# Eight-layer attention/FFN kernel on eight cores: value projection once per sequence, copied to padded rows; value bias moved into the output bias; first attention units reordered

## The chip, the cores and the metric

The kernel runs on one Trainium2 chip, the same program on all 8 cores, each with 4 of the 32 sequences. The cores exchange nothing. The metric is the device time in microseconds of the slowest core, the median over the runs.

## The reference, cut to what matters

The whole is eight residual layers: x = x + f(layernorm(x)), with f an attention over the context (layers 0, 2, 4, 6) or a feed-forward (1, 3, 5, 7). x is 32 sequences of 128 tokens of width 128; the context has 77 keys per sequence. Layers 0 and 2 are 16-head attentions, and the change touches these two alone:

```
q = (LN(x) @ Wq.T + bq)   -> 16 heads of 8
k = (ctx   @ Wk.T + bk)   -> 16 heads of 8
v = (ctx   @ Wv.T + bv)   -> 16 heads of 8
weights = softmax(q k^T / sqrt(8))       (layer 2: clipped and masked before)
out = (weights @ v) @ Wo.T + bo
```

As the weights of a head sum to 1, the value bias bv adds the constant bv @ Wo.T to every row of the output.

## The kernel before, in words

Five engine programs (SP for most loads, PE = TensorE, ACT = ScalarE, DVE = VectorE, POOL = GpSimd) run a list of phases, each in its own order, tied by semaphores. The phases are Start (loads, constants, first layer norm), x0 (layer 0), the tree FFN, x1 (layer 2), a mixture of experts, slot attention, a gated FFN, a plain attention and a last FFN. Everything stays in SBUF; weights come in once, in packs ("first" and "rest" for x0, "x1" for layer 2). A core works on its sequences in two pairs g = 0, 1.

**Start.** SP issues x of pair 0, ctxT, "rest", x of pair 1, then all later packs (lines 335 to 350). ACT issues "first" (identity, w_q, w_k, biases; line 362). PE runs 44 dummy matmuls on a zero tile (`keep_clock`, lines 225 to 231, called at line 356), and behind them in its queue stands the first transpose. DVE zeroes the padded values of layer 0 and writes their ones (lines 419, 424), takes the statistics of pair 0 (lines 243 to 252), POOL raises the variance to the power -1/2 (line 258), DVE normalises (line 266).

**Head attention** (`HeadsAttention`, from line 549). Heads go in quads. Scores of a unit (sequence j, half of the heads; 8 units per layer) are two matmuls (line 603, each two instructions in the trace, x4 for a unit). DVE takes the maximum and subtracts it (lines 632, 634), ACT exponentiates (797), PE transposes the powers in two groups of three 128-row chunks (721, tiles written to banks 4 and 5), ACT copies them out (805), PE multiplies by the padded values (735; the ones column gives the denominators), ACT takes the sums (813) and DVE divides (850, 853). The loop in `tensor` writes the order out by hand: unit i is transposed, unit i + 2 is scored, unit i is summed. Work for the next phase (`aside`) stands inside it; for layer 0 the aside makes the keys and values of layer 2.

**Padded values** (`HeadsContext`). The keys of each head are padded from 77 to SPAN = 96 rows, and four heads are laid one below the other over three chunks of 128 rows. ctxT therefore stands twice in a row (shape 128 x 4 x 2 x 96), and for each chunk c a window of 128 columns of it is multiplied with w_v for each sequence (`make_v`, line 461: 4 matmuls, 8 instructions, per chunk), so that the values come out in padded order. `take_v` (line 475, DVE) adds the bias and writes the pieces, 2 + 2 + 3 instructions for the three chunks. In layer 0 all of this is in the prologue of x0; that of layer 2 stands in units 2, 3 and 4 of x0.

**Prologue of x0.** PE: transpose pair 0 (line 275), keys (430), queries of pair 0 (589), 4 dummy matmuls, values chunk 0, scores of units 0 and 1, transpose pair 1, values chunk 1, queries of pair 1, values chunk 2. ACT: copy xnT, keys, queries (673), xnT of pair 1, queries of pair 1, exponentials of unit 0. DVE: queries (683), statistics of pair 1, a cast of the identity (867), softmax(0), normalise pair 1, take_v(0), queries of pair 1, softmax(1), take_v(1), take_v(2), softmax(2). POOL: `own` for sequence 0 (line 446: keys masked to one head slot), the power for pair 1 (258), `own` for sequences 1 to 3, the zeros and ones of layer 2's padded values (419, 424), two more memsets (1184, 1187), the output bias added to x (699).

Of the kernel before, what the change touches and what calls it, by code (L numbers as in the profile page):

```python
# [28 lines left out]
PAIR = 2  # L29
# [119 lines left out]
HEADS_REST = [("w_v", 128, (DIM,)), ("w_o", 128, (DIM,)), ("b_v", 128, (DIM,)), ("b_o", 128, (DIM,))]  # L149
# [22 lines left out]
class Chip:  # L172
# [5 lines left out]
    def __init__(self, nc, top, dram):  # L178
# [18 lines left out]
        self.ctxT = sb("ctxT", [128, SEQS, 2, SPAN])  # L197
# [129 lines left out]
class Start(Phase):  # L327
# [5 lines left out]
    def sync(self, sp):  # L333
# [3 lines left out]
        sp.dma_start(chip.ctxT[:, :, :, :], d["ctxT"][:, :, :, :]).then_inc(chip.ctxT_in, 16)  # L337
# [41 lines left out]
class HeadsContext:  # L379
# [16 lines left out]
    def __init__(self, chip, name, k_bank, v_banks, clipped):  # L396
        self.chip, self.name, self.clipped = chip, name, clipped
        self.k_bank, self.v_banks = k_bank, v_banks
# [4 lines left out]
        self.v = sb(f"{name}_v", [128, SEQS, QUADS, self.CHUNKS, self.WIDTH])  # L403
        self.filled, self.k_made, self.k_ready, self.own_ready, self.v_made, self.v_ready = (
# [10 lines left out]

    def fill(self, instructions, engine):

        flat = self.v[:, :, :, :, :].rearrange("p b g c w -> p (b g c w)")
        instructions.memset(flat, 0.0).then_inc(self.filled, 1)
# [7 lines left out]
    def make_k(self, pe):  # L427
# [3 lines left out]
                                   self.chip.ctxT[:, :, 0, 0:KEYS], start=True, stop=True)\  # L431
# [18 lines left out]
    def make_v(self, pe, c):  # L450

        if self.v_banks[c] == self.k_bank:
            pe.wait_ge(self.k_ready, 1)
        if c and self.v_banks[c] == self.v_banks[c - 1]:
            pe.wait_ge(self.v_ready, c)
        if c == 0:
            self.w.wait_rest(pe)
        first_key = 128 * c % SPAN
        for j in range(SEQS):
            keys = self.chip.ctxT[:, j, :, :].rearrange("p a k -> p (a k)")  # L460
            last = self.chip.nc.tensor.matmul(self.chip.bank[:, self.v_banks[c], seq(j)],  # L461
                                              keys[:, first_key:first_key + 128], self.w["w_v"],
# [3 lines left out]
    def take_v(self, dve, c):  # L466
        if c == 0:
            self.w.wait_rest(dve)
            dve.wait_ge(self.filled, 1 + len(self.PIECES))
# [2131 lines left out]
```

## Time and profile before

| what | value |
|---|---|
| median of 3 runs | 241.1 us (241.69, 238.71, 241.10) |
| the profiled execution, device time | 238.57 us |
| its span on the slowest core (3) | 236.8 us |
| spans of the 8 cores | 232.6 to 236.8 us |
| mean granted TensorE clock by core | 0.957 to 0.993, core 3 0.964 |
| busy share on core 3 | PE 92%, DVE 64%, ACT 45%, POOL 20% |
| share of PE in the chain that ended last | 70% |

The span is from the first to the last instruction of a core; the device time has 1.8 us around it. Rows below are of core 3 unless a group says otherwise. In them "L266" is line 266 of the listing, x2 a count of instructions, and times are microseconds from the span's start.

### The profile page before, as it was taken

The numbers are of one execution on the slowest core, as the hardware profiler recorded it, in microseconds if no ns is written. First come the engines' busy times: TensorE is split into PE (matmuls) and PEld (weight loads), VectorE is DVE, ScalarE is ACT, GpSimd is POOL, SyncE is SP. The second block draws the span as 40 slices with busy tenths as digits, with TensorE's granted clock in tenths as the row PEclk, the third lists the DMA queues.
The fourth block names the chain that finished last, engine by engine and source line by source line (L and its number), as shares of the span: only waits on it lengthen the run. The fifth ranks groups of instructions, "written<-read, shape, count | busy, mean of one in ns | idle before, by whom it ended". The sixth has DMA issues, their size and how long they took to land.

```text
span 236.8 us, 3847 instructions; the slowest of 8 cores (232.6 to 236.8 us)
## 1 busy us (share of the span) xinstructions
PE 217.9 (92%) x1325; PEld 172.5 (73%) x1325; DVE 150.6 (64%) x510; ACT 105.8 (45%) x276; POOL 47.5 (20%) x77
## 2 busy tenths in 40 slices
PE   8957999799999979899889988999999989999995
PEld 5735899787887848788746766878788764688872
DVE  4476667639668678976376944267766677255672
ACT  2304543853443754664566451366666513503112
POOL 5192040101001045444110001302112120720110
PEclk9988999999999999999999999999999999888888
DMA  6999400000000000000000000000000000000001
GB/s 119 277 303 334 158 1 3 1 0 3 0 0 1 3 0 0 1 3 1 0 4 0 0 0 3 0 0 0 4 0 1 3 0 0 0 3 1 0 0 44
DMA packets 3067, 7.54 MB, mean 32 GB/s; under 512 B 283, under 2 KB 1819, under 8 KB 2664
## 3 DMA queue, kind: packets, MB, share of 16 engines
q1 hardware_dynamic: 2904, 7.10, 10.0%
q10 hardware_dynamic: 144, 0.20, 0.4%
q8 instruction: 10, 0.16, 0.3%
q14 instruction: 9, 0.07, 0.1%
HBM read 7.03 MB, written 0.26 MB: 31 GB/s over the span
## 4 chain that ended last, share of the span: by engine, by line
PE 70%; DVE 16%; ACT 5%; issue 5%; POOL 2%; POOLq 0%; DVEq 0%; ACTq 0%
PE bank L229 9%; PE bank L735 7%; PE bank L603 6%; PE bank L979 5%; PE bank L960 5%; PE bank L1337 4%; PE bank L721 3%; PE bank L2026 3%; PE bank L1308 3%; PE bank L461 2%; ACT slots_powers L1799 2%; PE bank L2041 2%; PE bank L275 2%; DVE xn L266 2%; PE bank L1667 1%
## 5 line engine op out<-in xcount | busy, mean ns | idle before, releaser
L229 PE MATMUL bank<-idle 128*128 128x256 bf16 x275 | 38.0, 297 | 1.0 <-POOL rms_eps L373 1.0
L229 PEld LDWEIGHTS bank<-idle 128*128 128x128 bf16 x275 | 28.8, 106 | 7.7 <-POOL rms_eps L373 1.0
L258 POOL TENSOR_TENSOR ln_rstd<-ln_shifted_var,minus_half 128x2 f32<-128x2 f32 x16 | 11.2, 702 | 97.8 <-DVE ln_shifted_var L252 97.8
L735 PEld LDWEIGHTS bank<-x_v,head_powersT 128*128 128x128 f32 x192 | 24.0, 192 | 1.0 <-DVE x_v L475 0.6
L735 PE MATMUL bank<-x_v,head_powersT 128*128 128x36 f32 x192 | 24.3, 268 | 0.4 <-DVE x_v L475 0.4
L805 ACT COPY head_powersT<-bank 128x384 f32<-128x384 f32 x32 | 15.1, 480 | 18.0 <-PE bank L721 17.9
L721 PE MATMUL bank<-w_first,head_powers 128*128 128x128 f32 x96 | 16.1, 280 | 5.2 <-ACT head_powersT L805 2.6
L1030 ACT ACTIVATE wide<-bank,w_tree_in 128x256 f32<-128x256 f32 (+1 forms) x32 | 13.5, 470 | 14.6 <-DVE tree_decide L1064 14.6
L603 PE MATMUL bank<-x_own_kT,head_qT 128*128 128x308 f32 x64 | 19.3, 427 | 0.5 <-ACT head_qT L673 0.5
L721 PEld LDWEIGHTS bank<-w_first,head_powers 128*128 128x128 f32 x96 | 11.9, 152 | 8.3 <-issue 3.6
L960 PE MATMUL bank<-xnT,w_tree_in 128*128 128x256 f32 (+1 forms) x64 | 17.3, 385 | 0.3 <-ACT wide L1030 0.2
L979 PE MATMUL bank<-wide,w_tree_out 128*128 128x256 f32 (+1 forms) x64 | 16.5, 379 | 0.0
L1075 DVE SCALAR_TENSOR_TENSOR wide<-bank,w_tree_in,wide 128x256 f32<-128x256 f32 (+1 forms) x32 | 14.0, 479 | 1.4 <-PE bank L970 0.8
L266 DVE TENSOR_SCALAR xn<-x_stream,ln_mean_var,ln_rstd 128x128 f32<-128x128 f32 x32 | 12.2, 469 | 2.7 <-POOL ln_rstd L258 2.7
L603 PEld LDWEIGHTS bank<-x_own_kT,head_qT 128*128 128x128 f32 x64 | 11.1, 190 | 3.7 <-ACT head_qT L673 0.7
L960 PEld LDWEIGHTS bank<-xnT,w_tree_in 128*128 128x128 f32 (+1 forms) x64 | 11.4, 189 | 2.8 <-ACT wide L1030 1.5
L641 POOL TENSOR_TENSOR head_below<-head_below,head_largest 128x616 f32<-128x616 f32 x8 | 9.8, 1220 | 14.9 <-DVE head_largest L630 14.9
L797 ACT ACTIVATE head_powers<-head_below 128x616 f32<-128x616 f32 x16 | 11.6, 727 | 2.1 <-POOL head_below L641 1.9
L301 DVE TENSOR_TENSOR x_stream<-bank,x_stream 128x256 f32<-128x256 f32 x14 | 5.9, 422 | 10.4 <-PE bank L2045 4.7
L979 PEld LDWEIGHTS bank<-wide,w_tree_out 128*128 128x128 f32 (+1 forms) x64 | 11.0, 190 | 1.0
L1064 DVE TENSOR_SCALAR tree_decide<-bank,w_tree_in 128x256 bf16<-128x256 f32 x16 | 7.7, 483 | 5.8 <-PE bank L960 5.8
L1337 PE MATMUL bank<-wide,w_moe 128*128 128x256 f32 x36 | 9.8, 396 | 1.2 <-ACT wide L1406 0.8
(245 smaller groups left out, 419.6 us busy)
## 6 DMA issues: line engine op xcount, KB each, us to landing
w_moe<-in_moe SPq DMA_DIRECT2D x1, 1184.0 KB, 17.6
w_tree_in<-in_tree_in SPq DMA_DIRECT2D x1, 1029.0 KB, 12.7
w_tree_out<-in_tree_out SPq DMA_DIRECT2D x1, 1024.0 KB, 15.0
w_gated<-in_gated SPq DMA_DIRECT2D x1, 584.0 KB, 18.3
w_slots<-in_slots SPq DMA_DIRECT2D x1, 580.0 KB, 14.9
w_x<-in_x SPq DMA_DIRECT2D x1, 387.0 KB, 9.4
ctxT<-in_ctxT SPq DMA_DIRECT2D x1, 384.0 KB, 5.8
w_masks<-in_masks SPq DMA_DIRECT2D x1, 335.8 KB, 13.7
```

The source lines that it names most:

```text
L229: self.nc.tensor.matmul(self.bank[:, bank, cols(0)], self.idle[:, :], self.idle[:, 0:1].broadcast_to([128, PAIR * TOK]), start=True, stop= ...
L266: last = self.nc.vector.tensor_scalar(self.xn[:, j, :], self.x[:, j, :], self.mean_var[:, j, 0:1], self.rstd[:, j:j + 1], ALU.subtract, AL ...
L603: last = chip.nc.tensor.matmul(chip.bank[:, self.SCORES + quad, 0:QUAD * KEYS], buf.qT[:, quad, seq(j)], self.context.own_kT[:, j, :, :] . ...
L721: last = nc.tensor.transpose(bank[:, self.TURNED + g, c * TOK:(c + 1) * TOK], padded[:, at:at + 128], chip.ident[:, :])
L735: last = nc.tensor.matmul(bank[:, self.SUMS, self.WIDTH * part:self.WIDTH * (part + 1)], buf.powersT[:, part, c * TOK:(c + 1) * TOK], self ...
L797: nc.scalar.activation(buf.powers[:, i % 2, :, 0:KEYS], buf.below[:, i % 2, :, :], ACT.Exp, scale=self.SCALE).then_inc(self.buf.powers_rea ...
L805: nc.scalar.copy(buf.powersT[:, q % QUADS, :], bank[:, self.TURNED + g, 0:self.CHUNKS * TOK])\
L960: nc.tensor.matmul(bank[0:m, self.IN + k % self.IN_BANKS, cols(0)], w_in[:, at:at + m], chip.xnT[:, cols(g)], start=True, stop=True)\
L979: nc.tensor.matmul(bank[:, self.OUT[g], cols(0)], w_out[0:m, t, c, :], self.masked[0:m, k % self.BUFFERS, cols(g)], start=(k % self.PER == ...
L1030: nc.scalar.activation(self.act_of[0:m, k % self.BUFFERS, cols(g)], bank[0:m, self.IN + k % self.IN_BANKS, cols(0)], ACT.Silu, bias=b_in[0 ...
L1075: nc.vector.scalar_tensor_tensor(out=self.masked[0:m, k % self.BUFFERS, cols(g)], in0=bank[0:m, self.COUNT + c, cols(0)], scalar=target[0: ...
L1337: nc.tensor.matmul(bank[:, self.OUT[g], cols(0)], w["w_down"][:, k, :], self.units[:, k, cols(g)], start=(n == 0), stop=(n == self.C - 1))\
```

## The change

Values of a sequence are projected once: 96 columns of ctxT (now stored once, shape 128 x 4 x 96) by w_v, four matmuls (8 instructions) per layer. The result has one row per key. Nine copies (table MOVED: chunk, head slot, destination rows, first source row) bring it to the padded places, with a shift of partitions where source and destination rows differ. In layer 0 all nine are ACT's, four ahead of the copy of xnT for pair 1 and five behind it; in layer 2 five are ACT's (unit 2) and four DVE's (unit 3). The value bias is no longer added; `make_bias` multiplies it with w_o (one more matmul per layer) and `take_bias` (DVE) adds b_o; POOL's `add_bias` waits for this and uses it. b_v is packed as one column in place of 128, so "rest" and "x1" are 63 KB smaller each, ctxT 192 KB.

Order: "first" is issued by SP behind x of pair 0, no longer by ACT. 44 dummy matmuls become 28, and the 4 before the values go. Layer 0's ones are written by DVE (7 memsets) after its first normalise. PE's prologue is: transpose pair 0, keys, queries, values, scores(0), transpose pair 1, scores(1), bias, queries of pair 1. DVE's is: ones, queries, statistics of pair 1, normalise pair 1, softmax(0), take_bias, softmax(1), queries of pair 1, cast of the identity, softmax(2). ACT takes the queries of pair 1 after the exponentials of unit 1.

```diff
@@ Chip, layouts, packs
-HEADS_REST = [("w_v", 128, (DIM,)), ("w_o", 128, (DIM,)), ("b_v", 128, (DIM,)), ("b_o", 128, (DIM,))]
+HEADS_REST = [("w_v", 128, (DIM,)), ("w_o", 128, (DIM,)), ("b_v", 128, (1,)), ("b_o", 128, (DIM,))]
-        self.ctxT = sb("ctxT", [128, SEQS, 2, SPAN])
+        self.ctxT = sb("ctxT", [128, SEQS, SPAN])
@@ Start
+        chip.w["first"].load(sp)
+        sp.dma_start(chip.ctxT[:, :, :], d["ctxT"][:, :, :]).then_inc(chip.ctxT_in, 16)
...
-        self.chip.keep_clock(pe, 44, TURN[1])
+        self.chip.keep_clock(pe, 28, TURN[1])
...
-        self.chip.w["first"].load(act)
...
-        self.x0.fill(self.chip.nc.vector, dve)
+        self.x0.fill_zeros(self.chip.nc.vector)
@@ HeadsContext
+    MOVED = [(0, 0, 0, 96, 0), (0, 1, 96, 128, 0), (1, 1, 0, 32, 32), (1, 1, 32, 64, 64),
+             (1, 2, 64, 128, 0), (2, 2, 0, 32, 64), (2, 3, 32, 64, 0), (2, 3, 64, 96, 32),
+             (2, 3, 96, 128, 64)]
+    def make_v(self, pe):
+
+        if self.v_bank == self.k_bank:
+            pe.wait_ge(self.k_ready, 1)
+        self.w.wait_rest(pe)
         for j in range(SEQS):
+            last = self.chip.nc.tensor.matmul(self.chip.bank[0:SPAN, self.v_bank, seq(j)],
+                                              self.chip.ctxT[:, j, :], self.w["w_v"],
                                               start=True, stop=True)
         last.then_inc(self.v_made, 1)
+    def make_bias(self, pe):
+        if self.b_bank == self.v_bank:
+            pe.wait_ge(self.v_ready, self.v_parts - 1)
+        self.chip.nc.tensor.matmul(self.chip.bank[:, self.b_bank, seq(3)],
+                                   self.w["b_v"].broadcast_to([128, 128]), self.w["w_o"],
+                                   start=True, stop=True).then_inc(self.v_made, 1)
+    def take_bias(self, dve):
+        dve.wait_ge(self.v_made, 2)
+        self.chip.nc.vector.tensor_tensor(
+            out=self.bias[:, :], in0=self.chip.bank[:, self.b_bank, seq(3)], in1=self.w["b_o"],
+            op=ALU.add).then_inc(self.v_ready, 1)
...
+    def take_v_by_act(self, act, first=0, last=None):
+        last = self.by_scalar if last is None else last
+        if first == 0:
+            self.wait_v(act)
+        for at in range(first, last):
+            out, made = self.piece(at)
+            done = self.chip.nc.scalar.copy(out, made)
+        if last == self.by_scalar:
+            done.then_inc(self.v_ready, 1)
+    def take_v(self, dve):
+        dve.wait_ge(self.v_ready, 1)
+        self.wait_v(dve)
+        for at in range(self.by_scalar, len(self.MOVED)):
+            out, made = self.piece(at)
+            last = self.chip.nc.vector.tensor_copy(out, made)
         last.then_inc(self.v_ready, 1)
@@ HeadsContext.aside: tensor 2 make_v, 4 make_bias; scalar 2 take_v_by_act; vector 3 take_v, 4 take_bias
@@ HeadsAttention.add_bias
-        self.w.wait_rest(pool)
+        pool.wait_ge(self.context.v_ready, self.context.v_parts)
@@ HeadsAttention.tensor
-            chip.keep_clock(pe, 4, self.TURNED)
-            self.context.make_v(pe, 0)
+            self.context.make_v(pe)
         pe.wait_ge(buf.filled, 2)
         if not self.follows:
-            for i in range(2):
-                self.scores(pe, i)
+            self.scores(pe, 0)
             chip.turn(pe, self.p, 1, self.turn_bank(1))
-            self.context.make_v(pe, 1)
+            self.scores(pe, 1)
+            self.context.make_bias(pe)
             self.project_q(pe, 1)
-            self.context.make_v(pe, 2)
@@ HeadsAttention.scalar
+            self.context.take_v_by_act(act, 0, 4)
             chip.take_turned(act, self.p, 1, self.turn_bank(1))
-            self.take_q_by_act(act, 1)
+            self.context.take_v_by_act(act, 4)
...
-            elif i == 1 and self.follows:
+            elif i == (1 if self.follows else 0):
                 self.take_q_by_act(act, 1)
@@ HeadsAttention.vector
+            self.context.fill_ones(nc.vector, dve)
             self.take_q_by_vector(dve, 0)
             dve.wait_ge(chip.x_in[1], 16)
             chip.statistics(dve, 0, 1)
+            chip.normalise(dve, self.p, 1)
+            self.softmax(dve, 0)
+            self.context.take_bias(dve)
+            self.softmax(dve, 1)
+            self.take_q_by_vector(dve, 1)
             nc.vector.tensor_copy(chip.ident16[:, :], chip.ident[:, :])\
                 .then_inc(chip.ident16_ready, 1)
-            self.softmax(dve, 0)
-            chip.normalise(dve, self.p, 1)
-            self.context.take_v(dve, 0)
-            self.take_q_by_vector(dve, 1)
-            self.softmax(dve, 1)
-            for c in range(1, self.CHUNKS):
-                self.context.take_v(dve, c)
@@ build
-        x0_context = HeadsContext(chip, "x0", 0, (4, 5, 6), False)
-        x1_context = HeadsContext(chip, "x1", TURN[1], (TURN[1],) * HeadsContext.CHUNKS, True)
+        x0_context = HeadsContext(chip, "x0", 0, 4, 6, 9, False)
+        x1_context = HeadsContext(chip, "x1", TURN[1], TURN[1], TURN[1], 5, True)
```

## Rows read from the trace of the kernel before

**Rows 1.** The page: its first line.

```profile
span 236.8 us, 3847 instructions; the slowest of 8 cores (232.6 to 236.8 us)
```

**Rows 2.** Chain that ended last, 0 to 45 us: start, length, what.

```profile
0.99 7.31 PE bank L229 x44
...
11.06 1.29 PE bank L603 x4
...
13.93 2.30 DVE xn L266 x2
...
25.20 0.36 PE bank L721 x3
25.56 1.04 PE bank L603 x4
...
26.92 0.59 PE bank L735 x6
...
31.02 0.97 PE bank L461 x8
```

**Rows 3.** Timeline of the prologue: start, length, engine, line, operation, idle before.

```profile
4.32 0.49 DVE L243 BATCH_NORM_STATS2 ln_stats<-x_stream 128x6 f32<-128x128 f32 x2 [0.64 <-DMA x_stream<-in_x]
6.14 2.16 PE L229 MATMUL bank<-idle 128*128 128x256 bf16 x18
6.19 0.60 DVE L266 TENSOR_SCALAR xn<-x_stream,ln_mean_var,ln_rstd 128x128 f32<-128x128 f32 x2 [0.90 <-POOL ln_rstd L258]
8.14 0.38 PE L275 MATMUL bank<-w_first,xn 128*128 128x128 f32 x2
9.82 0.99 DVE L683 TENSOR_SCALAR head_qT<-bank,w_first 32x256 f32<-32x256 f32 x2 [3.02 <-PE bank L589]
10.84 0.48 DVE L243 BATCH_NORM_STATS2 ln_stats<-x_stream 128x6 f32<-128x128 f32 x2
```

**Rows 4.** DMA issues of the page: size, time from issue to landing.

```profile
ctxT<-in_ctxT SPq DMA_DIRECT2D x1, 384.0 KB, 5.8
```

**Rows 5.** Timeline, POOL and DVE together, prologue and one place in x1.

```profile
11.89 0.70 POOL L258 TENSOR_TENSOR ln_rstd<-ln_shifted_var,minus_half 128x2 f32<-128x2 f32 x1 [1.39 <-DVE ln_shifted_var L252]
12.57 2.02 POOL L446 TENSOR_TENSOR x_own_kT<-x_kT,w_first 128x308 f32<-128x308 f32 x3
13.93 2.29 DVE L266 TENSOR_SCALAR xn<-x_stream,ln_mean_var,ln_rstd 128x128 f32<-128x128 f32 x2
14.53 1.53 POOL L419 MEMSET x_v<- 128x1728 f32 x1
...
90.16 1.50 DVE L266 TENSOR_SCALAR xn<-x_stream,ln_mean_var,ln_rstd 128x128 f32<-128x128 f32 x2
90.32 1.25 POOL L641 TENSOR_TENSOR head_below<-head_below,head_largest 128x616 f32<-128x616 f32 x1 [0.90 <-DVE head_largest L630]
```

**Rows 6.** Groups by line and shape, 0 to 45 us: busy us, mean ns.

```profile
L632 DVE TENSOR_REDUCE head_largest<-bank 128x8 f32<-128x616 f32 x8 | 6.4, 800 | 4.1 <-PE bank L603 4.1
...
L797 ACT ACTIVATE head_powers<-head_below 128x616 f32<-128x616 f32 x8 | 5.8, 727 | 0.0
L805 ACT COPY head_powersT<-bank 128x384 f32<-128x384 f32 x12 | 5.7, 478 | 9.0 <-PE bank L721 8.9
...
L673 ACT ACTIVATE head_qT<-bank,w_first 32x256 f32<-32x256 f32 x4 | 1.9, 465 | 2.3 <-PE bank L589 2.2
...
L475 DVE TENSOR_TENSOR x_v<-bank,w_x 64x128 f32<-64x128 f32 x3 | 0.9, 291 | 0.3 <-PE bank L461 0.3
...
L813 ACT COPY head_raw<-bank 128x144 f32<-128x144 f32 x2 | 0.6, 278 | 1.7 <-PE bank L735 1.7
```

**Rows 7.** Busy time by stretch (PE, PEld, DVE, ACT, POOL, granted clock, DMA share, GB/s).

```profile
16.20:19.50 3.30, 3.23 (x14) 3.06 (x15) 0.50 (x3) 0.37 (x1) 2.73 (x11) 0.52 0.99 321
```

**Rows 8.** The same, 200 to 237 us, of core 3, then of core 6.

```profile
200.00:237.00 37.00, 33.43 (x198) 24.98 (x196) 18.19 (x81) 9.82 (x37) 8.02 (x10) 0.81 0.03 8
...
200.00:237.00 37.00, 28.90 (x198) 21.86 (x196) 18.33 (x81) 9.96 (x37) 8.04 (x10) 0.99 0.03 8
```

More of the change, by code:

```diff
@@ L430, in make_k @@
         self.chip.nc.tensor.matmul(self.chip.bank[:, self.k_bank, 0:KCOLS], self.w["w_k"],
-                                   self.chip.ctxT[:, :, 0, 0:KEYS], start=True, stop=True)\
+                                   self.chip.ctxT[:, :, 0:KEYS], start=True, stop=True)\
             .then_inc(self.k_made, 1)
@@ L463, in make_v @@
                                               start=True, stop=True)
         last.then_inc(self.v_made, 1)
[L466 to L469, printed above, removed]
-        dve.wait_ge(self.v_made, c + 1)
-        b_v = self.w["b_v"]
-        for chunk, h, lo, hi in self.PIECES:
-            if chunk == c:
-                at, rows = h * (HEAD_DIM + 1), slice(lo, hi)
-                last = self.chip.nc.vector.tensor_tensor(
-                    out=self.v[rows, :, :, c, at:at + HEAD_DIM],
-                    in0=self.chip.bank[rows, self.v_banks[c], :].rearrange(
-                        "p (b g h d) -> p b g h d", b=SEQS, g=QUADS, h=QUAD)[:, :, :, h],
-                    in1=bc(b_v[rows, :].rearrange("p (g h d) -> p g h d", g=QUADS, h=QUAD)[:, :, h],
-                           1, SEQS),
-                    op=ALU.add)
+    def make_bias(self, pe):
[4 more added lines that the diff above has]
+                                   start=True, stop=True).then_inc(self.v_made, 1)
@@ new lines, in take_bias, with piece @@
+    def take_bias(self, dve):
[3 more added lines that the diff above has]
+            op=ALU.add).then_inc(self.v_ready, 1)
+    def piece(self, at):
+        c, h, lo, hi, first = self.MOVED[at]
+        to = h * (HEAD_DIM + 1)
+        return (self.v[lo:hi, :, :, c, to:to + HEAD_DIM],
+                self.chip.bank[first:first + hi - lo, self.v_bank, :].rearrange(
+                    "p (b g h d) -> p b g h d", b=SEQS, g=QUADS, h=QUAD)[:, :, :, h])
@@ L497, in aside @@
             self.make_k(engine)
-        elif what == "tensor" and 2 <= i <= 4:
-            self.make_v(engine, i - 2)
+        elif what == "tensor" and i == 2:
+            self.make_v(engine)
+        elif what == "tensor" and i == 4:
+            self.make_bias(engine)
         elif what == "scalar" and i == 1:
             self.take_k(engine)
-        elif what == "vector" and 2 <= i <= 4:
-            self.take_v(engine, i - 2)
-            if self.clipped and i == 4:
-                self.limits(engine)
+        elif what == "scalar" and i == 2:
+            self.take_v_by_act(engine)
+        elif what == "vector" and i == 3:
+            self.take_v(engine)
+        elif what == "vector" and i == 4:
+            self.take_bias(engine)
+            self.limits(engine)
     def aside_gpsimd(self, pool):
@@ L696, in add_bias @@
         x = self.chip.x[:, seqs(g), :]
[L697 removed]
+        pool.wait_ge(self.context.v_ready, self.context.v_parts)
         pool.wait_ge(self.chip.xn_ready, nth(self.p, g))
[L699 removed]
+        self.chip.nc.gpsimd.tensor_tensor(out=x, in0=x, in1=bc(self.context.bias[:, :], 1, PAIR), op=ALU.add)\
             .then_inc(self.buf.biased, 1)
@@ L2519, in layouts @@
     out = {"x": g["x"]}
-    ctxT = np.zeros((128, ALL_SEQS, 2, SPAN), f32)
-    ctxT[:, :, :, :KEYS] = g["ctx_1024"].transpose(2, 0, 1)[:, :, None, :]
+    ctxT = np.zeros((128, ALL_SEQS, SPAN), f32)
+    ctxT[:, :, :KEYS] = g["ctx_1024"].transpose(2, 0, 1)
     out["ctxT"] = ctxT
```

39 lines of the change are left out of this document (19 added, 20 removed).

## The prediction

> **What bounds the kernel now.** I read the page's first line (a span of 236.8 us, [rows 1]), then the chain that ended last, then the timeline of what the chain names, then the groups for durations. The chain shows two regimes in the part that the change touches. From 25.2 to 44 us every piece is PE's, end to end: transposes 0.36, scores of a unit 1.04, sums 0.59, and among them 0.97 for each chunk of layer 2's values [rows 2]. What leaves PE there comes off the time. Before 25.2 the chain hops: the dummy matmuls to 8.3, scores to 12.35, softmax, then 2.30 us in which DVE does nothing but two normalisations, and only then the transposes of pair 1 [rows 2]. The reader is to see that this is a chain of latencies in which PE is idle from about 13.4 to 16.2. The same two instructions took 0.60 us the first time [rows 3]. Beside the slow ones POOL ran without a gap: `own` from 12.57, the zeros of layer 2 from 14.53 to 16.06, and the normalisation ended at 16.22 [rows 5]. So the end of POOL's large memset sets it. After 45 us nothing of the kernel is edited except the semaphore counts, so what is gained by then should reach the end.
>
> **The change part by part.**
>
> *Start.* xn of pair 0 is ready at 6.79 (6.19 + 0.60), but the first transpose comes at 8.14 behind the 44 dummies [rows 3]. 18 of the 44 start from 6.14 to their end at 8.30, 0.12 each [rows 3]; the 16 that go thus give back about 1.9 us and the 28th is through at about 6.4. The first transpose then waits for xn. x of pair 0 ended DVE's wait at 4.32 [rows 3]; it is now alone in front of the queue, so it should come no later, perhaps half a microsecond earlier. "first" now stands behind it on SP and is wanted only at 6.5. ctxT landed 5.8 us after its issue at 384 KB [rows 4]; it halves, which pays for the 195 KB of "first" ahead of it. I put the first transpose at 6.6, 1.5 us earlier. Bounds: 0.9 (xn or ctxT a little late) and 1.9. The seven memsets of ones that DVE now does here fall in its 3.02 us of waiting for the queries [rows 3], and cost nothing; uncovered they would be about 0.9.
>
> *To the power of pair 1.* DVE's queries came 1.68 us after the first transpose and its statistics 2.70 after it [rows 3]; POOL's power ended at 12.59 [rows 5], 4.45 after it. All of this shifts as it is: the power ends at P = 6.6 + 4.45 = 11.1. Scores(0) ends at about 10.8: the queries at 9.3, then some 0.3 and 1.2 (the two units' first took 1.29, [rows 2]).
>
> *Normalise pair 1, now right behind the power and ahead of softmax(0).* This decides the size of the gain. X is the time at which xn of pair 1 is ready, 16.2 before. POOL goes from the power straight into three `own`s (2.02 together, 0.66 each) and the memset (1.53) [rows 5]. Three values are possible. Without a conflict X = P + 0.6 = 11.7. If POOL keeps DVE out until its run without a gap is over, as it seems to have done before, X = P + 2.02 + 1.53 = 14.7. Between them: layer 2 has a place where DVE's pair starts at 90.16 and POOL's subtraction at 90.32; the pair took 1.50 in place of 0.60 and ended 0.09 after POOL's 1.25 was over [rows 5]. So there the conflict was settled instruction by instruction: one DVE, one POOL, one DVE. Done so here, X = P + 0.66 + 0.3 + 0.66 + 0.3 = 13.1. In the prologue of before, the last `own` ended at 14.59 and the memset only writes, so that a hand-over for reading there and a block for writing until 16.06 would fit those rows too. I take 13.1 and keep 11.7 and 14.7 as ends.
>
> The Trainium skill (SBUF — State Buffer, Who interferes with whom) states that the ports which DVE's two-port modes share with GpSimd are held for a whole instruction by whoever issued first, while the other blocks fully. By that rule X would be 13.1; the trace agrees at 90.16 us, where the pair took 1.50, and leaves open in the prologue who gets the port between two GpSimd instructions that stand back to back.
>
> *From X to the steady loop.* PE transposes pair 1 (0.4 to 0.7), ACT copies it (0.4), done at X + 1.1. ACT then makes five pieces; the nearest ACT row is 128x144 from PSUM, 0.28 [rows 6], so X + 2.5. The first four ran before X, in time in which ACT waited anyway. Softmax(0) (two of 0.80, [rows 6]) is done by X + 1.7, so ACT is the late one; exponentials 0.73 [rows 6], X + 3.3. PE: transposes 0.36, scores(2) 1.04, transposes 0.36 [rows 2], X + 5.2. ACT's copy 0.48 and exponentials of unit 1, 0.73 [rows 6], X + 6.6. DVE's softmax(1) ends near X + 4 behind take_bias, earlier than that. With a 0.1 for the hand-over the transposes of unit 1 start at X + 6.7 = 19.8, against 25.2 before [rows 2]: 5.4 us. The copies of queries of pair 1 are hidden behind scores(3). Removed here: two chunks of values (16 instructions), seven DVE pieces of 0.29 [rows 6] and the wait for them. The clock: PE stood still before 16.3 and had a granted clock of 0.52 from 16.2 to 19.5, the lower level of 1.2 GHz for nearly all of it [rows 7]. In the new kernel PE waits from 10.8 to X, 2.3 us in place of 2.9, so it may fall again; the step after X is bound by ACT, so I charge nothing at 13.1 and 0.2 at 14.7, where PE waits 3.9 us.
>
> *Loop of x0.* Per layer-2 chunk 0.97 [rows 2]: two of three go, 1.94. The bias matmul adds two instructions of the eight, 0.24, and 0.05 for its load: 1.65 off. ACT's five pieces in unit 2 (1.4) fit between the exponentials and its next copy, where it waits most of a microsecond per copy (9.0 over 12, [rows 6]), and sums(3, 0) wants them half a microsecond later. DVE makes four pieces in unit 3 where it made two; that delays its next softmax by about half a microsecond, which the distance of two units covers. If this cover is gone it costs 0.6. POOL's add_bias now waits for the bias; behind it stand layer 2's `own`s, which wait for keys much later, and the sum itself is wanted at 43 us. The ident16 cast may wait for POOL, 0.7 at most, on DVE before softmax(2), which has slack.
>
> *Sum.* 5.4 + 1.65 = 7.0 us. The profiled execution of 238.57 (span 236.8 and 1.8 around it) becomes 231.6. It was the lowest of all; the median of the runs, 241.1, is 2.5 above, so the forecast is 241.1 - 7.0 = 234.1 us.
>
> **The rivals.**
>
> 1. *POOL holds the port through its run without a gap* (X = 14.7). For: at 14.53 a waiting DVE got nothing done for 1.5 us [rows 5]. Against: the place at 90.16. Transposes of unit 1 at 14.7 + 6.7 + 0.2 = 21.6, so 3.6 + 1.65 = 5.2 saved: 235.9.
>
> 2. *No conflict* (X = 11.7): DVE gets in ahead of `own`. Against: POOL needs no semaphore between the power and `own`, DVE does. 6.8 + 1.65 = 8.4 saved: 232.7.
>
> 3. *ACT becomes the bound.* The nine pieces have strided operands and shift partitions. If one costs 0.47, as the copies of 32 partitions by 256 do [rows 6], five cost 2.35: 0.95 more behind X, and 0.7 in unit 2 of the loop, where the slack ends. 7.0 - 1.7 = 5.3 saved: 235.8. Against: a piece has half as many elements per partition.
>
> 4. *The gain is given back further down* or the change doesn't do what it says: copies beyond 0.47 each, or a pack of the prologue that now lands late. Each microsecond that "rest" or x of pair 1 is late counts once. 4 us of this leave 3: 238.1.
>
> 5. *Slower: the granted clock.* From 200 us on core 3 had 0.81 and 33.43 us of PE work, core 6 had 0.99 and 28.90 for the same stage [rows 8]: 4.5 us for 37 us of stretch, 0.12 per microsecond. A PE with fewer gaps in front could meet the lower grant earlier on every run. It decides when the stretch on the slowest core grows by 58 us (7.0 / 0.12), to begin before 142 us; beginning at 125 it costs 9.1, so 2.1 slower: 243.2. Against: in the change PE does less work, not more.
>
> **How the numbers follow.** Forecast 0.43, rival 1 0.25, rival 2 0.10, rival 3 0.10, rival 4 0.07, rival 5 0.05. Two per cent (4.8 us) is about what a measurement of this kernel can tell from no change. The forecast and rivals 1, 2 and 3 lie above 4.8, but rivals 1 and 3 by 0.4 and 0.5 only, while the runs spread over 3 us; half of their 0.35 I count as within 2%. So faster 0.43 + 0.10 + 0.17 = 0.70, same 0.17 + 0.07 and 0.01 = 0.25, slower 0.05. The range goes from rival 2 with a base of 239 (230.5) to rivals 1 and 3 with the base of the highest run, 241.7 - 5.2 = 236.5, and part of rival 4: 238.0.
>
> **What would show it.** Right: the first transpose (L275) at 6.6; the power of pair 1 ending at 11.1; the two normalisations of pair 1 together 1.9 to 2.0 long; ACT's pieces 0.28 each; transposes of unit 1 near 19.8; 16 instructions for the values in place of the 48 of line 461; everything after 45 us shifted by 7.0. A pair of normalisations that is 3.6 long and ends with POOL's memset is rival 1, one of 0.6 is rival 2, pieces of 0.47 are rival 3. The prediction is wrong if the shift at the end of x0 is under 4.8 or is not found again at the end of the span.

## The result and the profile after

The changed kernel takes 233.57 us (median of 4 runs, 233.41 to 233.69) against 240.33 us of the kernel before (4 runs). The ratio is 0.9727, with a 95% interval of 0.9677 to 0.9778: 6.6 us off, faster by more than 2%. The profiled execution is 233.57 us, its slowest core 231.8; against the profiled one of before (238.57 and 236.8) that is 5.0 us. Verdicts go by fast runs: now and then an execution takes some per cent longer, with the cores of one die at a lower granted clock, as the one of 239.12 in experiment 4. Run again beside the experiments on another chip it took 230.20 us against 237.85, ratio 0.9704 (0.9634 to 0.9774).

First the page's first line, then the chain that ended last, of the kernel after on its slowest core 7 (start, length, what). L229 are the dummy matmuls, L275 the transposes of xn, L282 the copy of xnT, L266 the normalisation.

```profile
span 231.8 us, 3757 instructions; the slowest of 8 cores (224.6 to 231.8 us)
```

```profile
0.99 6.04 PE bank L229 x28
7.03 0.22 PE bank L275 x2
...
11.33 1.39 DVE xn L266 x2
...
12.77 0.45 PE bank L275 x2
13.24 0.37 ACT xnT L282
...
15.05 0.73 ACT head_powers L835
...
15.83 0.55 PE bank L761 x3
16.38 1.04 PE bank L643 x4
17.41 0.33 PE bank L761 x3
17.74 1.43 PE bank L775 x12
19.17 0.36 PE bank L761 x3
...
24.99 0.93 PE bank L469 x8
...
28.24 1.43 PE bank L775 x12
```

Lines have moved: scores are L643, transposes of powers L761, sums L775, values L469, the pieces on ACT L507. The chain has the hops that the prediction named: dummies, normalisation of pair 1 (2.30 in [rows 2], now 1.39), the copy of xnT, the five pieces, exponentials, transposes. The transposes of unit 1 stand at 19.17 where they stood at 25.20 [rows 2]. The prediction did not name what stands just ahead of them, PE's own sums of unit 0 (12 instructions, 17.74 to 19.17). In the loop line 469 is there once, and further on the sums of unit 3 are one piece of 12 and 1.43 us (at 28.24), where elsewhere two pieces of 6 take 0.59 each. That is 0.25 more than twice 0.59, and comes back in experiment 2.

The timeline of the same core, DVE and POOL:

```profile
11.27 2.02 POOL L459 TENSOR_TENSOR x_own_kT<-x_kT,w_first 128x308 f32<-128x308 f32 x3
11.33 1.38 DVE L266 TENSOR_SCALAR xn<-x_stream,ln_mean_var,ln_rstd 128x128 f32<-128x128 f32 x2 [0.82 <-POOL ln_rstd L258]
...
13.23 1.53 POOL L425 MEMSET x_v<- 128x1728 f32 x1
```

The pair of normalisations ends at 12.71, 0.1 behind the end of the second of the three `own`s (11.27 and twice 0.67), before the memset starts. POOL's three take 2.02, as in [rows 5]: DVE got through and took nothing from POOL.

Groups by line and shape (busy us, mean ns), 0 to 45 us:

```profile
L507 ACT COPY x_v<-bank 32x128 f32<-32x128 f32 x10 | 2.7, 274 | 0.1
...
L507 ACT COPY x_v<-bank 64x128 f32<-64x128 f32 x2 | 0.5, 262 | 0.0
...
L507 ACT COPY x_v<-bank 96x128 f32<-96x128 f32 x2 | 0.5, 262 | 0.8 <-PE bank L469 0.8
```

A piece costs 0.26 to 0.27 on ACT; the one of 96 partitions, which has no shift, takes as long as the shifted ones of 64.

**Where part of the gain went.** Up to the end of layer 0, 7.5 us are gained by the two chains (PE's run ends at 44.0 and at 36.5). The start of POOL's power for the next layer's pair 0 shows the gain on all cores: it stood at 44.5 to 45.3 us on the six cores that lost clock at 16 us, at 42.8 and 43.5 on the two others, and now stands at 36.4 to 37.6 on all. Yet the slowest core's span fell by only 5.0. Busy time by stretch on core 7 of the kernel after, then on core 1 (PE, PEld, DVE, ACT, POOL, granted clock, DMA share, GB/s):

```profile
40.00:42.00 2.00, 2.00 (x17) 2.00 (x15) 0.00 (x0) 0.85 (x2) 0.00 (x0) 0.73 0.00 0
42.00:44.00 2.00, 2.00 (x10) 2.00 (x10) 0.00 (x0) 0.17 (x1) 0.00 (x0) 0.50 0.00 0
44.00:46.00 2.00, 2.00 (x7) 1.53 (x7) 1.03 (x3) 0.62 (x3) 0.00 (x0) 0.50 0.00 0
46.00:48.00 2.00, 2.00 (x9) 1.45 (x9) 0.51 (x2) 1.10 (x4) 0.00 (x0) 0.57 0.00 0
```

```profile
42.00:44.00 2.00, 1.84 (x10) 1.01 (x9) 1.17 (x3) 1.22 (x4) 0.00 (x0) 1.00 0.00 0
44.00:46.00 2.00, 2.00 (x15) 1.78 (x13) 1.76 (x8) 0.68 (x2) 0.00 (x0) 1.00 0.00 0
```

PE is busy in both, but on core 7 it gets 7 matmuls done from 44 to 46 where core 1 gets 15, at a granted clock of 0.50, the level of 1.2 GHz. Five of eight cores have this (0, 2, 4, 6, 7). Between the powers of layer 1's two pairs they take 12.7 us, the other three 10.0: 2.7 us for the fall. In the kernel before, six cores had theirs from 16 us on ([rows 7], 0.52) and the two others near 114 us. There it cost 2.4 to 2.5 us (12.9 or 13.0 between two powers in place of 10.5); at 16 us it cost 1.5, as from the power of layer 0's pair 1 to that of layer 1's pair 0 the six cores take 33.1 and the two others 31.7.

The slowest core's 5.0 us are thus 7.5 gained by the end of layer 0, less 2.7 for the fall, less 0.2 in layer 2 (23.83 in place of 23.65 between the powers around it, on all eight cores; its cause was not looked for), and 0.4 gained in the last stretch, where the clock is low in both kernels.

### The profile page after: what moved, and what is told of

Its sections match the earlier page's. It is cut to its first block, busy times and chain, and to the rows that moved or that the text cites. A ratio compares the mean times of both kernels' runs of the same rounds, so it can differ in the third digit from the quotient of the medians.

```text
span 231.8 us, 3757 instructions; the slowest of 8 cores (224.6 to 231.8 us)
## 1 busy us (share of the span) xinstructions
PE 214.1 (92%) x1277; PEld 168.9 (73%) x1277; DVE 148.2 (64%) x502; ACT 109.6 (47%) x290; POOL 47.6 (21%) x77
## 4 chain that ended last, share of the span: by engine, by line
PE 70%; DVE 15%; ACT 7%; issue 5%; POOL 2%; POOLq 0%; DVEq 0%; ACTq 0%
PE bank L229 8%; PE bank L775 8%; PE bank L643 6%; PE bank L998 6%; PE bank L1017 5%; PE bank L761 4%; PE bank L1375 4%; PE bank L2064 3%; PE bank L1346 3%; ACT slots_powers L1837 2%; PE bank L2079 2%; PE bank L275 2%; PE bank L1705 1%; DVE xn L266 1%; PE bank L1008 1%
## 5 line engine op out<-in xcount | busy, mean ns | idle before, releaser
L229 PE MATMUL bank<-idle 128*128 128x256 bf16 x255 | 36.1, 301 | 1.0 <-POOL rms_eps L373 1.0
L229 PEld LDWEIGHTS bank<-idle 128*128 128x128 bf16 x255 | 27.2, 108 | 7.4 <-POOL rms_eps L373 1.0
L775 PEld LDWEIGHTS bank<-x_v,head_powersT 128*128 128x128 f32 x192 | 25.4, 200 | 0.6
L775 PE MATMUL bank<-x_v,head_powersT 128*128 128x36 f32 x192 | 25.7, 276 | 0.0
L761 PE MATMUL bank<-w_first,head_powers 128*128 128x128 f32 x96 | 16.0, 279 | 5.2 <-ACT head_powersT L843 2.6
L643 PE MATMUL bank<-x_own_kT,head_qT 128*128 128x308 f32 x64 | 19.5, 426 | 0.7 <-ACT head_qT L713 0.5
L998 PE MATMUL bank<-xnT,w_tree_in 128*128 128x256 f32 (+1 forms) x64 | 18.9, 416 | 0.3 <-ACT wide L1068 0.3
L761 PEld LDWEIGHTS bank<-w_first,head_powers 128*128 128x128 f32 x96 | 11.9, 151 | 8.4 <-issue 3.6
L998 PEld LDWEIGHTS bank<-xnT,w_tree_in 128*128 128x128 f32 (+1 forms) x64 | 12.5, 207 | 2.7 <-ACT wide L1068 1.1
L643 PEld LDWEIGHTS bank<-x_own_kT,head_qT 128*128 128x128 f32 x64 | 11.0, 190 | 3.7 <-issue 0.8
L266 DVE TENSOR_SCALAR xn<-x_stream,ln_mean_var,ln_rstd 128x128 f32<-128x128 f32 x32 | 11.3, 393 | 3.5 <-POOL ln_rstd L258 3.5
## 6 DMA issues: line engine op xcount, KB each, us to landing
w_tree_out<-in_tree_out SPq DMA_DIRECT2D x1, 1024.0 KB, 12.7
```

What stands on the lines that cost most here:

```text
L229: self.nc.tensor.matmul(self.bank[:, bank, cols(0)], self.idle[:, :], self.idle[:, 0:1].broadcast_to([128, PAIR * TOK]), start=True, stop= ...
L266: last = self.nc.vector.tensor_scalar(self.xn[:, j, :], self.x[:, j, :], self.mean_var[:, j, 0:1], self.rstd[:, j:j + 1], ALU.subtract, AL ...
L643: last = chip.nc.tensor.matmul(chip.bank[:, self.SCORES + quad, 0:QUAD * KEYS], buf.qT[:, quad, seq(j)], self.context.own_kT[:, j, :, :] . ...
L761: last = nc.tensor.transpose(bank[:, self.TURNED + g, c * TOK:(c + 1) * TOK], padded[:, at:at + 128], chip.ident[:, :])
L775: last = nc.tensor.matmul(bank[:, self.SUMS, self.WIDTH * part:self.WIDTH * (part + 1)], buf.powersT[:, part, c * TOK:(c + 1) * TOK], self ...
L998: nc.tensor.matmul(bank[0:m, self.IN + k % self.IN_BANKS, cols(0)], w_in[:, at:at + m], chip.xnT[:, cols(g)], start=True, stop=True)\
```

## The experiments

Eleven runs were made, on three chips, each time beside the kernel before on the same chip. A second measure helps where the clock's falls blur the time: the **mark**, the start of POOL's power for layer 1's pair 0 at the end of layer 0, over the eight cores. It is 42.8 to 45.3 before and 36.4 to 37.6 after. The start differs by over a microsecond between cores, so the **distance** from the start of POOL's power for layer 0's pair 1 to the mark is sharper: 31.7 before without a fall of the clock and 33.1 with one; 27.0 after, and 27.5 on core 3. That core had a fall of its own, from 12.3 us on. The first four kernels ran together beside a kernel before of 237.85 us.

### 1. The order of softmax(0) and the normalisation of pair 1, alone

In the kernel before:

```diff
-            self.softmax(dve, 0)
             chip.normalise(dve, self.p, 1)
+            self.softmax(dve, 0)
```

> The kernel before with one edit: on VectorE the normalisation of pair 1 stands ahead of softmax(0) instead of behind it. Theory (one VectorE instruction gets through at each end of a GpSimd instruction, as the changed kernel's trace suggests): the pair starts right behind the power at 12.6 us, lasts 1.4 us in place of 2.3 and xn of pair 1 is ready at 14.0 in place of 16.2; softmax(0) then starts at 14.0 in place of 12.4, but the exponentials of unit 0 waited until 20.5 anyway, so the transposes of unit 1 come about 2 us earlier than 25.2 and the time falls by 1.5 to 2 us, about 0.8%. Rival (GpSimd keeps VectorE out until its run without a gap is over): the pair lasts from 12.6 to 16.2, softmax(0) comes after it, and the time rises by about 1 us.

Measured: 234.85 us, ratio 0.9879 (0.9839 to 0.9919), 2.9 us off: less time, but under 2%. Mark 41.0 to 42.2. Timeline of its core 6:

```profile
13.12 2.02 POOL L446 TENSOR_TENSOR x_own_kT<-x_kT,w_first 128x308 f32<-128x308 f32 x3
13.18 1.38 DVE L266 TENSOR_SCALAR xn<-x_stream,ln_mean_var,ln_rstd 128x128 f32<-128x128 f32 x2 [0.69 <-POOL ln_rstd L258]
```

The pair lasts 1.38, as the theory has it and against the rival. The gain is about one microsecond larger than expected. PE's wait ahead of pair 1 is 0.69 us in place of 2.90, and no core has the fall at 16 us. The distance is 29.8 on all eight cores: 1.9 under the 31.7 of the cores without a fall before, which is the order alone and what was expected, and 3.3 under the 33.1 of those with one, which is the order and the fall.

The reverse, in the kernel after:

```diff
-            chip.normalise(dve, self.p, 1)
             self.softmax(dve, 0)
+            chip.normalise(dve, self.p, 1)
```

> The changed kernel with softmax(0) ahead of the normalisation of pair 1, as in the kernel before. Theory: the pair starts at about 12.7, meets the last GpSimd tensor operation and then the memset of 1.53 us, lasts 2.0 to 2.3 us, and xn of pair 1 is ready at 14.8 in place of 12.7. The transposes of unit 0 come 1.9 us later (17.7 in place of 15.8) since ScalarE's five pieces stand behind the copy of xnT, and the time is 1.9 us above that of the changed kernel. Rival (the order of the two does not matter since softmax(0) is on the path as well): no difference beyond 0.5 us.

Measured: 233.97 us, ratio 0.9848 (0.9819 to 0.9878), 2.9 us above the changed kernel by the ratios 0.9727 and 0.9848, and 3.4 by its second ratio, 0.9704. Mark 39.7 to 41.2, 3.3 to 3.6 later. Core 6:

```profile
11.21 2.02 POOL L459 TENSOR_TENSOR x_own_kT<-x_kT,w_first 128x308 f32<-128x308 f32 x3
...
12.57 2.29 DVE L266 TENSOR_SCALAR xn<-x_stream,ln_mean_var,ln_rstd 128x128 f32<-128x128 f32 x2
13.18 1.53 POOL L425 MEMSET x_v<- 128x1728 f32 x1
...
14.91 0.69 PE L275 MATMUL bank<-w_first,xn 128*128 128x128 f32 x2 [3.93 <-DVE xn L266]
```

The pair came 0.6 before the memset and lasts until it is over, 2.29 as in [rows 5]. The transposes behind it take 0.69 in place of 0.44 after 3.93 us of waiting: the slower clock, here on all eight cores. The distance is 30.1 to 30.6, 3.1 to 3.7 more than 27.0. Of this 2.2 is the order (xn is ready 4.3 after the start of the power in place of 2.1) where 1.9 was expected, and the other 0.9 to 1.5 come with the fall, which the expectation left out.

### 2. The start and the values in the loop

```diff
-        self.chip.keep_clock(pe, 28, TURN[1])
+        self.chip.keep_clock(pe, 44, TURN[1])
```

> The changed kernel with 44 dummy matmuls in front in place of 28. Theory: the first transpose comes at about 8.1 in place of 6.9, everything behind it shifts by 1.2 to 1.3 us, and so does the time. Rival (the start is not on the path since the data of pair 1 or the value weights come last): the transposes of unit 1 shift by less than 0.5 us.

Measured: 231.37 us, ratio 0.9724 (0.9691 to 0.9757). Mark 37.9 to 39.2, 1.4 to 1.6 later, slightly more than expected; the distance is unchanged at 27.0. The time does not show it: its ratio equals that of the changed kernel, 0.9727 and 0.9704. Here only two cores had the fall at 41 us. The ratios of two chips are too coarse for 1.3 us, and by the time alone this run decides nothing; by the mark it decides for the theory.

```diff
-        elif what == "tensor" and i == 4:
-            self.make_bias(engine)
+        elif what == "tensor" and i in (3, 4):
+            for j in range(SEQS):
+                self.chip.nc.tensor.matmul(self.chip.bank[0:SPAN, 4, 384:512],
+                                           self.chip.ctxT[:, j, :], self.w["w_v"],
+                                           start=True, stop=True)
+            if i == 4:
+                self.make_bias(engine)
```

> The changed kernel with eight more instructions of value projection (written to columns that nobody reads) in unit 3 and eight in unit 4 of layer 0, where the second and third chunk stood. Theory: TensorE is the bound there, so the loop of layer 0 gets longer by two times 0.97, less 0.25 since the first of them fills a wait for ScalarE's copy that the changed kernel shows in unit 3: 1.7 us. Rival (ScalarE or VectorE bounds the loop now): less than 1 us.

Measured: 231.94 us, ratio 0.9760 (0.9732 to 0.9788). Mark 38.1 to 39.2, 1.6 to 1.7 later; the distance is 28.5 (29.1 on two cores with a fall at 12 us), 1.5 more. This is near the theory's 1.7 and over the rival's 1. The two ratios of the changed kernel put it 0.8 and 1.3 us above, but they are from other chips. The chain of its core 0 in unit 3 (sums are L780, the added instructions L537):

```profile
27.96 0.60 PE bank L780 x6
28.56 0.93 PE bank L537 x8
29.49 0.59 PE bank L780 x6
```

With the eight instructions between them the sums take 0.60 and 0.59; without them 1.43. So removing 0.93 uncovers 0.25, in which PE waits for ACT's second copy of the unit (on core 7 of the kernel after that copy runs from 28.27 to 28.75, and the seventh sum starts at 28.80).

### 3. GpSimd out of the way

Beside the changed kernel again, on one chip:

> The changed kernel again, as the one to compare with on the chip of these runs. If the clock of TensorE drops on the same stretch as before (40 to 47 us, on five of eight cores), its ratio to the kernel before is 0.973 again; if a chip on which the kernel before runs at 237.9 us has fewer such drops, the ratio may be a half per cent off in either direction.

Measured: 230.20 us (230.09 to 230.28), ratio 0.9704 (0.9634 to 0.9774). The fall at 41 us is on one core only (core 7, the slowest, 228.4 of span; the others 224.7 to 225.9). It did not vanish from the others: cores 1 to 5 have theirs at 12 us, as core 3 had in the first profile. There ACT is the late one, and the fall costs only 0.5 us (distance 27.5 in place of 27.0). Core 3 of this run, at 12 and at 40 us:

```profile
12.00:16.00 4.00, 3.96 (x13) 2.93 (x14) 2.36 (x4) 2.44 (x7) 3.54 (x12) 0.57 1.02 335
...
40.00:44.00 4.00, 3.87 (x30) 3.27 (x28) 0.94 (x3) 1.41 (x4) 0.00 (x0) 1.00 0.00 0
```

```diff
             self.chip.power(pool, self.p, 1)
+            pool.wait_ge(self.chip.xn_ready, nth(self.p, 1))
             for j in range(1, SEQS):
                 self.context.own(pool, j)
```

> The changed kernel, with GpSimd's three remaining key operations (own) waiting for the normalisation of pair 1. Theory (GpSimd and VectorE hinder each other instruction by instruction): the pair lasts 0.60 us in place of 1.38, xn of pair 1 comes 0.75 us earlier and so do the transposes of unit 0 and 1; the end of layer 0 and the time fall by 0.7 us. GpSimd's own work starts 0.6 us later and is not on the path. Rival (the pair's length is not GpSimd's doing): the pair stays at 1.38 us.

Measured: 229.70 us, 0.5 below the run beside it; ratio 0.9673 (0.9598 to 0.9747), so by the time alone unclear. The pair, on its core 3:

```profile
10.88 0.60 DVE L266 TENSOR_SCALAR xn<-x_stream,ln_mean_var,ln_rstd 128x128 f32<-128x128 f32 x2 [0.81 <-POOL ln_rstd L258]
...
11.56 2.03 POOL L459 TENSOR_TENSOR x_own_kT<-x_kT,w_first 128x308 f32<-128x308 f32 x3 [0.72 <-DVE xn L266]
```

0.60 it is, and the mark 35.8 to 36.5 in place of 36.6 to 37.5; the distance is 26.2, 0.8 less. What the pair loses beside GpSimd is GpSimd's doing. That the time shows only 0.5 goes with the falls: PE now waits 0.95 us ahead of pair 1 in place of 1.73 and no core falls at 12 us, but four (0 to 3) fall at 41 us where one did, and two others near 107 us.

### 4. ScalarE behind xn of pair 1

```diff
+        self.spare = sb(f"{name}_spare", [128, 4, DIM])
...
+            for at in range(4):
+                c, h, lo, hi, first = self.context.MOVED[at + 4]
+                nc.scalar.copy(self.context.spare[lo:hi, at].rearrange(
+                    "p (b g d) -> p b g d", b=SEQS, g=QUADS), self.context.piece(at + 4)[1])
             self.context.take_v_by_act(act, 4)
```

> The changed kernel with four more copies of value pieces on ScalarE (to a spare tile that nobody reads) between the copy of xnT for pair 1 and the five pieces. Theory (ScalarE is the late one from X on): a piece is 0.28, the exponentials of unit 0 and the transposes of unit 0 and 1 come 1.1 us later, and the time rises by 1.1 us. Rival (the softmax chain on VectorE or TensorE's clock bounds this stretch): less than 0.4 us.

Measured: 232.75 us, ratio 0.9783 (0.9708 to 0.9859); its four runs go from 230.11 to 239.12, so the time is inconclusive. Its profile is not:

```profile
13.34 1.06 ACT L864 COPY x_spare<-bank 64x128 f32<-64x128 f32 x4
14.41 1.39 ACT L508 COPY x_v<-bank 64x128 f32<-64x128 f32 x5
15.83 0.72 ACT L836 ACTIVATE head_powers<-head_below 128x616 f32<-128x616 f32 x1
```

The exponentials of unit 0 come 3.36 after the transposes of pair 1 (12.47 on this core 0), 2.28 in the changed kernel (12.58 and 14.86): 1.08 later for 1.06 of copies. The delay reaches the end of the layer: the distance is 28.0 on the cores without a fall, 1.1 more. ACT's five pieces are on the path there, as the theory has it.

### 5. The clock's fall, and a better version

On the chip of experiment 3, the table load moved, in the changed kernel:

```diff
@@ unit 5
-                if self.next_table:
-                    chip.load_table(self.next_table)
@@ unit 7, behind the copy of xnT
+                if self.next_table:
+                    chip.load_table(self.next_table)
```

> The changed kernel, with ScalarE's table load for the next layer moved from unit 5 behind the copy of xnT in unit 7 of layer 0. Theory: TensorE's wait of 1.4 us or more for the copies that stand behind the load (36.7 to 38.9 us) goes, while the load of 1.3 us now delays the copy of the last sums by about 1 us, of which half reaches the tree layer: 0.5 to 1.5 us are saved. And if it is this wait that lets TensorE's granted clock fall at 41 us on most cores, the fall goes too, another 2.6 us on those cores. Rival: the fall does not come from this wait, and stays on about the same number of cores.

Measured: 228.77 us, 1.4 below the run beside it; ratio 0.9619 (0.9536 to 0.9702). From the mark to the power of pair 1 it takes 9.2 us in place of 10.0, on all eight cores; none has the fall at 41 us. Cores 3, 5 and 7 have one from 106 us on instead, which costs 2.2 to 2.5.

```diff
-        chip.keep_clock(pe, 3, self.SCORES)
+        chip.keep_clock(pe, 20 if not self.follows else 3, self.SCORES)
```

> The changed kernel, with 20 dummy matmuls in place of 3 where TensorE waits at the end of layer 0 (36.4 to 38.9 us), nothing else. Theory (the wait lets the granted clock fall): the fall at 41 us is gone on all cores, the slowest core and the time are 2 to 3 us lower; the dummies themselves cost nothing since they end before the wait does. Rival (the fall does not depend on this wait): the same number of cores show it, and the time is the same within 0.5 us.

Measured: 229.90 us, 0.3 below the run beside it. Busy time by stretch on core 0, first of the kernel after (its first profile), then of this one:

```profile
40.00:48.00 8.00, 8.00 (x37) 7.08 (x36) 1.73 (x5) 2.75 (x8) 0.00 (x0) 0.57 0.00 0
106.00:116.00 10.00, 8.47 (x63) 6.95 (x63) 5.20 (x29) 5.32 (x14) 1.93 (x2) 1.00 0.00 0
```

```profile
40.00:48.00 8.00, 7.84 (x51) 6.31 (x49) 4.08 (x17) 3.15 (x9) 0.48 (x1) 1.00 0.00 0
106.00:116.00 10.00, 9.79 (x50) 8.62 (x51) 3.60 (x18) 4.17 (x12) 0.00 (x0) 0.66 0.00 0
```

Theory and rival are each half right. No core has the fall at 41 us, but one core in eight had it in the run beside this one, so this run alone shows little; the count over all runs stands below. Four cores (0, 2, 5, 6) now fall at 108 us, behind the same wait at the end of layer 2, and the time stays. The dummies also outlast the wait: 10.35 us from the mark to the power of pair 1 in place of 10.0.

Experiment 4 and the last two ran on a third chip (kernel before 237.56). Both waits filled:

```diff
-        chip.keep_clock(pe, 3, self.SCORES)
+        chip.keep_clock(pe, 14 if self.follows else 17, self.SCORES)
```

> The changed kernel with 17 dummies in place of 3 at the end of layer 0 and 14 in place of 3 at the end of layer 2, nothing else. Theory (each wait of more than a microsecond lets the clock fall on the cores that had no fall yet): no fall at 41 or 106 us, and the time is 1.5 to 2.5 us under the changed kernel. Rival (the fall moves on to the next stretch of the kernel): the time is the same within 0.5 us, with the fall at another place.

Measured: 227.95 us, ratio 0.9588 (0.9556 to 0.9621), that is 2.8 us below the changed kernel by its ratio of 0.9704 on another chip. Its cores:

```profile
core 0: 225.2 us, clock 1.000
core 1: 225.1 us, clock 1.000
...
core 3: 225.8 us, clock 0.992
...
core 6: 226.1 us, clock 0.999
```

All eight are between 225.1 and 226.1 us, and on none is a stretch between the powers of two layers longer than on an undisturbed core. The distance from the mark to the power of pair 1 stays at 10.0, so 17 dummies do not outlast the first wait. Filling the second wait did what filling the first alone did not, as far as two chips can be compared.

Together: `own` behind the normalisation, the late table load, 14 dummies at the end of layer 2.

> The changed kernel with GpSimd's key operations waiting for the normalisation of pair 1 (0.75 us), the table load late (0.9 us to the tree layer), and 14 dummies in place of 3 at the end of layer 2, where TensorE waits 1.2 to 1.4 us (104 to 105 us). Theory: the first two add to 1.6 us, and with both waits gone the fall of the granted clock at 41 and at 106 us is gone on all cores: 227 us or less, 3 below the changed kernel. Rival (the fall then comes at a later wait, as it moved from 41 to 106 us when the first wait alone was filled): 228 to 229 us, with a stretch of half clock on some cores further down.

Measured: 226.36 us (226.21 to 226.56), ratio 0.9514 (0.9482 to 0.9546). It beats both kernels: the interval lies below that of the changed kernel (from 0.9634). The mark is 35.9 to 36.6. The expectation that no core falls is wrong in part. Stretch 104 to 114 us, core 0:

```profile
104.00:114.00 10.00, 9.96 (x59) 8.02 (x56) 4.63 (x25) 4.91 (x14) 0.00 (x0) 0.83 0.00 0
```

Five cores show this, the three others 1.00; it costs 0.8 to 1.0 us (11.3 to 11.5 in place of 10.5 between the powers of the two pairs), as the clock is low for about half as long as in the full falls there. PE had no gap between 100 and 108 us on this core: the wait was filled, and the clock fell from 108.2 us on all the same. Why these and not those of the kernel with both waits filled stays open.

**The falls over all thirteen profiles.** Cores whose granted clock fell to 0.50 for some microseconds, up to 125 us, by place (one more stands at 17 us in experiment 4):

| place, and PE's wait ahead of it | kernels | cores with a fall |
|---|---|---|
| ahead of the transposes of pair 1 (12 to 16 us), wait 0.7 to 1.1 us | normalisation first in the kernel before; `own` waiting; the three together | 0 of 24 |
| the same, wait 1.7 to 2.2 us (one of 1.5) | the changed kernel twice and six variants | 15 of 64 |
| the same, wait 2.9 us | the kernel before | 6 of 8 |
| the same, wait 3.9 or 4.1 us | normalisation last in the kernel after | 8 of 8 |
| behind the end of layer 0, wait 1.36 us | all with this wait as it was | 16 of 72 |
| the same, wait filled or removed | the last four | 0 of 32 |
| behind the end of layer 2, wait 1.20 us | all with this wait as it was | 18 of 88, and 12 short ones |
| the same, wait filled | the last two | 0 of 16, and 5 short ones |

The full falls go with the waits. The short ones at the last place (0.8 to 1.0 us each) do not go when the wait is filled.

## Why the prediction was right, and where not

It said 234.1 us and 7.0 off; 233.57 and 6.6 by the ratio came, inside its range, and the mechanism it forecast for the part up to the end of layer 0 is there. Its last step missed, and the nearness of the number is in part luck. By its own steps:

- *Start.* The first transpose at 6.6: measured 5.70 on the fastest core, 6.87 on the slowest. xn of pair 0 was no longer late (x ended DVE's wait at 3.06, 4.32 in [rows 3]); the 28 dummies set it (they ended at 7.03 on core 7, where the forecast had 6.4 and xn as the last). The power of pair 1 ended at 11.30 there, forecast 11.1; over the eight cores it came 1.5 earlier than before, as forecast.
- *X.* Forecast 13.1 with a pair of 1.9 to 2.0, measured 12.71 with 1.38. Instruction by instruction was right, and rivals 1 and 2 fall (3.6 and 0.6 long). The term was mis-sized since it let POOL and DVE take turns in which each waits for the other, 0.66 + 0.3 twice. The traces show that POOL is not held up (2.02 or 2.03 with or without DVE) and that a DVE instruction ends 0.1 after each end of a POOL instruction, so that the pair costs two ends of POOL: 0.7 + 0.7. This fits the slow pair of before: it arrived in the last `own`, and its second end was that of the memset, 1.5 us later. In layer 2's place, too, the pair ended 0.09 after POOL's instruction [rows 5]. POOL does run without a gap [rows 5]; what rival 1 had wrong is that this keeps DVE out until the run is over. The Trainium skill (SBUF — State Buffer, Who interferes with whom) has the shared ports held for a whole instruction of the one that issued first; the trace agrees, with 0.60 for the pair alone and 1.38 beside three operations of 0.7.
- *From X to unit 1.* Forecast 6.7 us, measured 6.5 (19.17 less 12.71), pieces 0.27 for 0.28. ACT was the late one up to the transposes of unit 0, as the fourth experiment shows. The last hop was another: the forecast had ACT's exponentials of unit 1 there, which ended at 18.88, but PE was busy with the sums of unit 0 until 19.17, a term that the forecast left out. The clock, charged with nothing here, did fall on core 3 and on five cores of the other chip, for 0.5 us; and 0.2 at a wait of 3.9 us was too little, as experiment 1 measured 0.9 to 1.5. Rival 3 falls, and so does rival 4's late pack (no DMA stands in the chain). Against [rows 2] 6.0 us were gained by then, forecast 5.4. These 6.0 contain the 1.5 of core 3's fall at 16 us before, which the forecast carried along without a term for it.
- *Loop.* Forecast 1.65, measured 1.45 (18.82 us before from 25.20 to 44.02, 17.37 after). The mis-sized term is the cover that went with the second chunk: the sums of unit 3 wait 0.25 for ACT's copy. ACT's and DVE's pieces did fit.
- *What is gained by 45 us reaches the end.* This step missed. 7.5 us were gained at the end of layer 0, 0.5 more than forecast, and on five cores 2.7 of them were given back by a fall of the granted clock, behind a wait of 1.36 us that was in the kernel all along. Layer 2 also takes 0.2 us longer. The prediction had thought of the clock at X, where it charged nothing, and as rival 5 in the last stage. It had not asked where a core falls that no longer falls at 16 us. A wait that had cost only itself began to cost 2.7 us more. Rival 5 did not decide: four cores (2, 3, 6, 7) have a granted clock of 0.81 in the last stretch where two had it [rows 8], but on the slowest core the stretch between its two last powers of pair 1 is as long as before (12.9 us).
- *The sum.* Between the two profiled executions 5.0 us are gained, not 7.0. The medians differ by 6.8 and the ratio gives 6.6, because the other executions of the kernel before were longer than the profiled one (238.57 against 238.71 to 241.69) and those of the kernel after were not (233.41 to 233.69). The clocks of those executions of before are not known, so why they were longer is open, and that the forecast of 234.1 lies 0.5 from the result owes something to it.

Why a core has its fall at one wait and not at another is not settled. In the first profile of the changed kernel five cores had it at 41 us and one at 12 us, in the second one at 41 us and five at 12 us. What is shown is that at the transposes of pair 1 falls are the rarer the shorter the wait, that at the two later places no full fall came behind a filled wait (0 of 32 and 0 of 16 cores), and that they can then come at the next place. Whether the fall at 41 us in the kernel after is the one removed at 16 us is argued from this and not shown core by core.

## What to carry to other kernels

Put a short VectorE operation that reads and writes SBUF ahead of a long run of GpSimd, not into it: here each instruction of the normalisation waited for one end of a GpSimd instruction, and the length of that one set the price. When a stretch is made shorter, look at every wait of TensorE behind it, and fill or remove them together. Filling the first alone saved 0.3 us, as falls came at the next; filling both saved 2.8, with the reservation that the two were compared over two chips. Where work is taken out of a bound engine's queue, ask which copy it covered. Judge such steps by the distance between two instructions on every core: it repeats to 0.1 us where the time is blurred by the clock.

## What was not expected of the hardware

- The granted clock fell to 0.50 when PE was busy again: on core 7 PE waited from 37.5 to 38.9 us, was busy from there, and the clock fell at 40.9 us. What a fall costs depends on the place: 2.7 us at 41 us, 2.2 to 2.5 behind the end of layer 2 (0.8 to 1.0 for a short one), 1.5 at 16 us before and 0.5 at 12 us after, where PE waits for others anyway.
- GpSimd's run of three operations took 2.02 or 2.03 us in every kernel, whether two VectorE instructions were in conflict with it or none. The whole price falls on VectorE.
- A GpSimd memset, which reads nothing, holds up the normalisation too: in both kernels in which it meets it the pair ends 0.15 or 0.16 us after the memset (2.29 long in both; on one core 2.42).
